# Delta rule: convolution built in PSUM, k's squares summed by ScalarE, identity added by VectorE, decay from a constant stationary with log g in two parts

### Which function is being tuned?

```python
mixed = silu(causal_depthwise_conv(qkv, conv_weight))   # 4 taps along the sequence
q = l2norm(q) * 128 ** -0.5
k = l2norm(k)                                           # x * rsqrt(sum(x * x) + 1e-6)
g = -exp(A_log) * softplus(a + dt_bias)
beta = sigmoid(b)
for t in range(512):                                    # state: 128 x 128 for each value head
    state = state * exp(g[t])
    delta = (v[t] - k[t] @ state) * beta[t]
    state = state + outer(k[t], delta)
    out[t] = q[t] @ state
out = out * rsqrt(mean(out * out) + 1e-6) * norm_weight * silu(z)
x = x + out @ W_out
```

### What does the change do?

The convolution's first product is made by ScalarE in place in the bank that the projection came in (`pb(q)` and so on), with the last tap. VectorE adds the three other taps there, ScalarE's tanh and VectorE's gate read it, and the bank goes to its next use after the gate. The k block's squares are no longer summed over partitions by TensorE: ScalarE squares the transposed k with `accum_out`, four instructions of 128 columns. In N, the product with the identity that ScalarE's copy had followed is left out, and VectorE adds `ut` while it evicts. D has the constant matrix `later` as its stationary operand, and log g, split into a rounded part and a rest (LOGH, LOGL), is multiplied into the moving one by GpSimd; two products of 512 columns for each half take the place of four of 128. `ORDER` is rewritten on all four engines.

```diff
-                link(nc.vector.tensor_scalar(part(LOGG), ln, -1.0, None, ALU.mult))
+                link(nc.vector.tensor_scalar(lgh[:, :, :], ln, -1.0, None, ALU.mult))
+                link(nc.vector.tensor_copy(part(LOGH), lgh[:, :, :].bitcast(F32)))
+                link(nc.vector.scalar_tensor_tensor(part(LOGL), ln, -1.0, lgh[:, :, :].bitcast(F32), ALU.mult, ALU.subtract))
...
-    cv = sb("cv", [P, 2, BATCH, P])
+    v2 = sb("v2", [P, 2, BATCH, P])
     th = sb("th", [P, 2, BATCH, P])
     k2 = sb("k2", [P, BATCH, P])
-    sq = sb("sq", [P, 2, BATCH, P])
-    v2 = sq
+    sq = sb("sq", [P, BATCH, P])
...
+    gd = sb("gd", [P, 2, HU, P], F32R)
+    later = sb("later", [P, P], F32R)
...
-    READER = {"q": ("raw_ready", 1), "k": ("raw_ready", 2), "v0": ("raw_ready", 3), "v1": ("raw_ready", 4),
+    READER = {"q": ("gated", 1), "k": ("gated", 2), "v0": ("gated", 3), "v1": ("gated", 4),
...
                        [(wh[:, k, off:off + P], wl[:, k, off:off + P], tok(xh, k), tok(xl, k)) for k in range(KT)]
                        ).then_inc(M["pm_mm"].handle, 1)
         elif name == "sum":
-            M["squared"].wait(pe, s.k, 2)
+            M["squared"].wait(pe, s.k)
             bank_free(pe, s, name)
-            for j in range(2):
-                for b in range(BATCH):
-                    m = nc.tensor.matmul(pb("sum")[:, j * BATCH + b:j * BATCH + b + 1], sq[:, j, b, :], core.ones[:, 0:1],
-                                         start=True, stop=True)
+            for b in range(BATCH):
+                m = nc.tensor.matmul(pb("sum")[:, b:b + 1], sq[:, b, :], core.ones[:, 0:1], start=True, stop=True)
             m.then_inc(M["pm_mm"].handle, 1)
...
             for h in halves:
                 M["gm_ready"].wait(pe, s.k, h + 1)
                 M["p_ready"].wait(pe, s.k - 1, F_AT + h + 1)
-                for u in range(HU * h, HU * h + HU):
-                    m = nc.tensor.matmul(b3(xbank[h])[:, u - HU * h, :], gm[:, u, :], core.incl, start=True, stop=True)
-                m.then_inc(M["d_mm"].handle, 1)
+                M["later_ready"].wait(pe, 0)
+                nc.tensor.matmul(b3(xbank[h]), later[:, :], gd[:, 0, :, :], start=True, stop=False)
+                nc.tensor.matmul(b3(xbank[h]), later[:, :], gd[:, 1, :, :], start=False, stop=True
+                                 ).then_inc(M["d_mm"].handle, 1)
         elif name == "KK":
             M["kc_ready"].wait(pe, s.k)
             M["gated"].wait(pe, s.k, 1)
             for h in halves:
-                M["u_next"].wait(pe, s.k - 1, U_FULL + h + 1)
+                M["u_ready"].wait(pe, s.k - 1, h + 1)
                 for j in range(HB):
...
             for h in halves:
                 M["p_ready"].wait(pe, s.k, F_AT + h + 1)
                 M["u_next"].wait(pe, s.k, U_FULL)
-                nc.tensor.matmul(b3(ybank[h]), core.ident_h, ut[:, hs(h), :], start=True, stop=False)
                 for u in range(HU):
                     m = nc.tensor.matmul(b3(ybank[h])[:, u, :], pm[:, HU * h + u, :], ut[:, HU * h + u, :],
-                                         start=False, stop=u == HU - 1)
+                                         start=True, stop=True)
                 m.then_inc(M["u_mm"].handle, 1)
...
 
             blk = ("q0", "k0", "v00", "v10").index(name)
             M["raw_ready"].wait(act, s.k, blk + 1)
-            M["halo_ready"].wait(act, s.k, blk + 1)
             M["fact_ready"].wait(act, s.head)
-            M["gated"].wait(act, s.k if blk >= 2 else s.k - 1, (blk - 2) % BLKS + 1)
-            M["tanh_ready"].wait(act, s.k if blk >= 2 else s.k - 1, (blk - 2) % BLKS + 1)
-            nc.scalar.activation(cv[:, blk % 2, :, :], raw[:, blk, :, 0:P], ACT.Copy, scale=tap(s.par, blk, 0)
-                                 ).then_inc(M["tap_ready"].handle, 1)
+            y = b3(pb(list(USE)[blk]))
+            nc.scalar.activation(y, y, ACT.Copy, scale=tap(s.par, blk, TAPS - 1)).then_inc(M["tap_ready"].handle, 1)
         elif name in ("qt", "kt_", "v0t", "v1t"):
             blk = ("qt", "kt_", "v0t", "v1t").index(name)
...
                 M["gated"].wait(act, s.k, blk - 1)
             else:
                 M["z_ready"].wait(act, s.k - 1, blk + 1)
-            nc.scalar.activation(th[:, blk % 2, :, :], cv[:, blk % 2, :, :], ACT.Tanh, scale=0.5
+            nc.scalar.activation(th[:, blk % 2, :, :], b3(pb(list(USE)[blk])), ACT.Tanh, scale=0.5
                                  ).then_inc(M["tanh_ready"].handle, 1)
-        elif name in ("sqq", "sqk"):
-            j = ("sqq", "sqk").index(name)
-            M["gated"].wait(act, s.k, j + 1)
-            M["pm_mm"].wait(act, s.k - 1, USE["vt0"] + 1 + j)
-            src = kq[:, s.ring, :, 1, :] if j == 0 else k2[:, :, :]
-            nc.scalar.activation(sq[:, j, :, :], src, ACT.Square).then_inc(M["squared"].handle, 1)
+        elif name == "sqq":
+            M["gated"].wait(act, s.k, 1)
+            M["k_sums"].wait(act, s.k - 1)
+            nc.scalar.activation(sq[:, :, :], kq[:, s.ring, :, 1, :], ACT.Square).then_inc(M["squared"].handle, 1)
+        elif name == "sqk":
+            M["pm_mm"].wait(act, s.k, USE["kt"] + 1)
+            M["rk_own"].wait(act, s.k - 1)
+            for b in range(BATCH):
+                m = nc.scalar.activation(sq[:, b, :], b3(pb("kt"))[:, b, :], ACT.Square, accum_out=ssq[:, 1, b:b + 1])
+            m.then_inc(M["k_sums"].handle, 1)
         elif name in ("z0", "z1"):
...
-            for h in halves:
-                M["u_mm"].wait(act, s.k, N_AT + h + 1)
-                M["dl_mm"].wait(act, s.chain, h + 1)
-                nc.scalar.activation(u1[:, s.two, hs(h), :], b3(ybank[h]), ACT.Copy).then_inc(M["u_next"].handle, 1)
         elif name in ("W0", "W1"):
...
             M["raw_ready"].wait(dve, s.k, blk + 1)
             M["halo_ready"].wait(dve, s.k, blk + 1)
             M["fact_ready"].wait(dve, s.head)
-            y = cv[:, blk % 2, :, :]
+            y = b3(pb(list(USE)[blk]))
             own = M["conv_own"]
             for j in (halves if len(halves) == 1 else range(1, TAPS)):
                 if j > 1:
                     own.wait(dve, s.k, (TAPS - 2) * blk + j - 1)
-                m = nc.vector.scalar_tensor_tensor(y, raw[:, blk, :, j:j + P], tap(s.par, blk, j), y, ALU.mult, ALU.add)
+                m = nc.vector.scalar_tensor_tensor(y, raw[:, blk, :, j - 1:j - 1 + P], tap(s.par, blk, j - 1), y,
+                                                   ALU.mult, ALU.add)
                 m.then_inc((own if j < TAPS - 1 else M["conv_ready"]).handle, 1)
         elif name in ("qg", "kg", "v0g", "v1g"):
...
+                M["pm_mm"].wait(dve, s.k - 1, USE["vt0"] + blk - 1)
             dst = (kq[:, s.ring, :, 1, :], k2[:, :, :], v2[:, 0, :, :], v2[:, 1, :, :])[blk]
 
-            nc.vector.scalar_tensor_tensor(dst, th[:, blk % 2, :, :], 1.0, cv[:, blk % 2, :, :],
+            nc.vector.scalar_tensor_tensor(dst, th[:, blk % 2, :, :], 1.0, b3(pb(list(USE)[blk])),
                                            ALU.add, ALU.mult).then_inc(M["gated"].handle, 1)
         elif name == "sum":
             M["pm_mm"].wait(dve, s.k, USE["sum"] + 1)
-            M["rk_ready"].wait(dve, s.k - 1)
-            nc.vector.tensor_copy(ssq[:, :, :], pb(name)[:, 0:2 * BATCH].rearrange("p (j b) -> p j b", j=2)
-                                  ).then_inc(M["sums_read"].handle, 1)
+            M["qe_ready"].wait(dve, s.k - 1)
+            nc.vector.tensor_copy(ssq[:, 0, :], pb(name)[:, 0:BATCH]).then_inc(M["sums_read"].handle, 1)
         elif name in ("z0", "z1"):
             h = int(name[1])
...
                 M["p_mm"].wait(dve, s.k, F_AT + h + 1)
                 nc.vector.tensor_tensor(pm[:, hs(h), :], b3(xbank[h]), tile_of(core.ident, HU), ALU.add
                                         ).then_inc(M["p_ready"].handle, 1)
+        elif name == "N":
+            for h in halves:
+                M["u_mm"].wait(dve, s.k, N_AT + h + 1)
+                M["dl_mm"].wait(dve, s.chain, h + 1)
+                nc.vector.tensor_tensor(u1[:, s.two, hs(h), :], b3(ybank[h]), ut[:, hs(h), :], ALU.add
+                                        ).then_inc(M["u_ready"].handle, 1)
         elif name == "ks":
             M["fact_ready"].wait(dve, s.head)
...
             m.then_inc(M["halo_ready"].handle, 1)
         elif name == "sum":
             M["sums_read"].wait(pool, s.k)
+            nc.gpsimd.tensor_scalar(qe[:, s.qe, :], ssq[:, 0, :], 1e-6 * P * P, 4e-6 * 1e-6 * P * P, ALU.mult, ALU.add
+                                    ).then_inc(M["qe_ready"].handle, 1)
+        elif name == "rk":
+            M["k_sums"].wait(pool, s.k)
             M["kt_ready"].wait(pool, s.k - 1)
-
             nc.gpsimd.tensor_scalar(rk[:, :], ssq[:, 1, :], 4e-6, None, ALU.add).then_inc(M["rk_own"].handle, 1)
-            M["rk_own"].wait(pool, s.k, 1)
-
-            nc.gpsimd.tensor_scalar(qe[:, s.qe, :], ssq[:, 0, :], 1e-6 * P * P, 4e-6 * 1e-6 * P * P, ALU.mult, ALU.add
```

(75 more changed lines are left out.)

### What does the profiler show before the change?

One profiled execution on the slowest core, in us unless ns is written; L12 is line 12 of the kernel. 1 busy time (PEld: TensorE's weight loads), 2 busy tenths in 40 slices (PEclk: granted clock), 3 DMA queues, 4 the chain that ended last, 5 costly groups with the idle time before them and its releaser, 6 DMA issues. The chain is left out here.

```text
span 4673.5 us, 115874 instructions
## 1 busy us (share of the span) xinstructions
PE 4148.2 (89%) x45686; PEld 3356.3 (72%) x45686; DVE 3319.4 (71%) x5289; ACT 1940.2 (42%) x4141; POOL 2393.6 (51%) x2355
## 2 busy tenths in 40 slices
PE   4899899999999999999999997799996788699999
PEld 3777777777777777777777776588885444478887
DVE  3788888888888888888888886555554555455565
ACT  2445555555555555555555453222221333222232
POOL 1566666666666666666666665243433111233442
PEclk9899999999999999999999998899997798799999
DMA  1000000000000000000000000222210000122221
GB/s 43 2 11 11 2 11 11 2 11 11 2 11 11 2 11 11 4 9 11 11 2 11 2 2 19 66 86 88 86 61 32 1 1 1 47 77 88 87 74 62
DMA packets 61302, 127.70 MB, mean 27 GB/s; under 512 B 12376, under 2 KB 17368, under 8 KB 58592
## 3 DMA queue, kind: packets, MB, share of 16 engines
q1 hardware_dynamic: 60768, 120.29, 8.2%
HBM read 117.09 MB, written 3.16 MB: 26 GB/s over the span
## 5 line engine op out<-in xcount | busy, mean ns | idle before, releaser
L837 DVE SCALAR_TENSOR_TENSOR d_cv<-d_raw,d_tabk,d_cv 128x512 f32<-128x512 f32 x768 | 814.7, 1061 | 212.2 <-ACT d_cv L738 180.3
L1518 POOL TENSOR_TENSOR f_il<-f_a,f_ih 128x512 fp32r<-128x512 f32 x264 | 341.4, 1295 | 787.2 <-ACT f_ih L1438 787.2
L1477 ACT ACTIVATE f_th<-f_bank 128x512 f32<-128x512 f32 x264 | 157.8, 598 | 807.6 <-PE f_bank L228 807.5
L1560 DVE SCALAR_TENSOR_TENSOR f_a<-f_th,f_bank 128x512 f32<-128x512 f32 x264 | 181.6, 688 | 403.0 <-ACT f_th L1477 403.0
L228 PE MATMUL f_bank<-f_xh,f_guh 128*128 128x512 f32 x1024 | 414.3, 405 | 0.0
L228 PE MATMUL f_bank<-f_xl,f_guh 128*128 128x512 f32 x1024 | 410.8, 401 | 0.0
L228 PE MATMUL f_bank<-f_xh,f_gul 128*128 128x512 f32 x1024 | 408.9, 399 | 0.0
L1399 PE MATMUL f_bank<-f_dph,f_ih 128*128 128x256 f32 x1024 | 292.3, 285 | 29.5 <-POOL f_il L1518 29.5
L1053 POOL TENSOR_TENSOR d_st<-d_st,d_tabk 128x512 f32<-128x512 f32 x96 | 121.4, 1265 | 374.2 <-issue 360.2
L747 ACT ACTIVATE d_th<-d_cv 128x512 f32<-128x512 f32 x256 | 159.4, 623 | 363.0 <-DVE d_cv L837 362.9
L1399 PE MATMUL f_bank<-f_dph,f_il 128*128 128x256 f32 x1024 | 292.9, 286 | 0.0
(11 more groups left out here) (300 smaller groups left out, 12350.5 us busy)
## 6 DMA issues: line engine op xcount, KB each, us to landing
f_wb<-f_held SPq DMA_DIRECT2D x512, 128.0 KB, 3.0
f_gur<-in_gu SPq DMA_DIRECT2D x16, 1024.0 KB, 6.0
a_wr<-in_w SPq DMA_DIRECT2D x16, 768.0 KB, 4.2
f_dpr<-in_dp SPq DMA_DIRECT2D x16, 512.0 KB, 7.1
a_wor<-in_wout SPq DMA_DIRECT2D x16, 256.0 KB, 4.5
x<-in_x SPq DMA_DIRECT2D x1, 2048.0 KB, 8.3
f_wb<-f_held SPq DMA_DIRECT2D x8, 256.0 KB, 3.8
out_x<-x SPq DMA_DIRECT2D x1, 2048.0 KB, 7.5
```

The source lines that it names most:

```text
L837: m = nc.vector.scalar_tensor_tensor(y, raw[:, blk, :, j:j + P], tap(s.par, blk, j), y, ALU.mult, ALU.add)
L1477: nc.scalar.activation(th[:, u.n % 2, :], bank[u.n % 2][:, :], ACT.Tanh, scale=0.5).then_inc(M["th"].handle, 1)
L1518: nc.gpsimd.tensor_tensor(il[:, u.n % 3, :], a3[:, u.n % 2, :], ih[:, u.n % 3, :].bitcast(F32), ALU.subtract).then_inc(M["il"].handle, 1)
L1560: nc.vector.scalar_tensor_tensor(a1[:, two, :], th[:, two, :], 1.0, bank[two][:, :], ALU.add, ALU.mult).then_inc(M["a1"].handle, 1)
```

### How fast was the old version?

| | before |
|---|---|
| median of three runs | 4666.87 us (4658.53 to 4671.6) |
| profiled execution, its own time | 4675.18 us |
| profiled execution, span | 4673.5 us |
| TensorE matmul busy over the span | 4148.2 us (89%) |
| VectorE busy over the span | 3319.4 us (71%) |
| GpSimd busy over the span | 2393.6 us (51%) |
| ScalarE busy over the span | 1940.2 us (42%) |
| mean granted clock of TensorE | 0.923 of full speed |

### What was predicted before the run?

TensorE was taken to set the pace, VectorE close behind. 2.3 us a step less on TensorE over 64 steps, 147 us, gave 4520 us; 25 us less idle time gave 4495 us, range 4400 to 4610.

### Did it help?

New time over old: 0.9616, so faster.

The kernel after takes 4490.22 us (median of four runs, 4482.72 to 4497.49), against 4669.24 us before in the same runs: a ratio of 0.9616, 95% interval 0.9586 to 0.9645. That is 179 us less. The profiled execution took 4482.72 us, its span is 4481.0 us, and the mean granted clock rose from 0.923 to 0.948.

A forecast was written before the change was run, and what follows sets the result against it.

The forecast's parts named there:

- the sum behind it: Whole kernel: 64 x 2.3 = 147 us less gives 4520 us, and 25 us of idle time less gives 4495 us.
- TensorE's removed work: TensorE in the delta rule: about 2.3 us a step less, 64 x 2.3 = 147 us.
- the relief of VectorE: VectorE: 3.2 us a step net; with the new order, about 0.4 us a step of TensorE's idle time goes, 25 us.
- the engine that sets the pace: Delta rule: TensorE, busy 919 of 1000 us, sets the pace; VectorE, busy 834, stands close behind and feeds it.
- 0.96 for the sums: TensorE's sums of squares: 2.0 us a step, half of those products go, 1.0 us forecast.
- 0.76 for the identity: TensorE's identity product in N goes: 3.8 us for five steps, 0.76 us a step forecast.
- 3.2 us a step were forecast: VectorE: convolution frees 4.6 us a step, two additions of N bring 1.4 us back, 3.2 us net.
- The operations of the convolution: VectorE's twelve convolution operations: 683 ns with one tensor in PSUM instead of 1068, freeing 4.6 us a step.
- TensorE's idle time: TensorE: 81 us idle in 25 steps, 3.2 us a step, stays except for about 0.4 us a step.
- five steps in 200 us: Delta rule: five steps fit in 200 us, so a step takes 40 us, with 64 steps.
- the decay's new form: TensorE: four products of 390 ns cost 1.6 instead of 2.1 us a step; GpSimd has room for two more multiplications.
- The rival: Projection banks held longer become the longest loop: a step grows 1.5 us, 4763 us; chance of slower by over 0.3%: 0.13.

### Why the time was forecast right, and the reason wrong

The forecast was 4495 us and 4490.22 us were measured, which is luck: the sum behind it doesn't hold. It priced TensorE's removed work at 147 us, which was worth far less beside the rest, and the relief of VectorE at 25 us, which was worth far more.

The main cause of the gain is the convolution's accumulator in PSUM, and what it does is relieve VectorE. Of two kernels with the new order that both had the decay's old form, the one with the accumulator in SBUF took 4702.01 us and the one with it in PSUM 4471.01: 231 us. VectorE is busy 35.2 us a step in the first and 31.9 us in the second. The other parts count less, or against the change.

- The forecast took TensorE for the engine that sets the pace, and so 2.3 us a step less on it for 147 us. This is the step that failed. The products are gone as priced (about 2.0 us a step by the two traces: 0.96 for the sums, 0.76 for the identity, 0.23 for the decay, where 0.5 was forecast). But with the sums of k and the identity product left out of the kernel before and nothing moved, the time was 0.9996 of before: TensorE just waited longer. Put back into the kernel after they cost 35 us, not the 111 us that 64 x 1.74 us would make. A busy share of 92% was taken for the pace. About half of the drop in TensorE's busy time was clock, which comes below.
- VectorE was taken to stand behind TensorE, so that relieving it gives only 25 us of idle time. The size of the relief was near, in part by luck: 3.2 us a step were forecast, 3.5 measured (35.9 to 32.4 us), but the twelve convolution operations gave 3.9 instead of 4.6 us, and the four gates gave 0.7 us that the forecast didn't count. What it is worth was mis-sized. A cut of 2.2 us a step of VectorE's work in the kernel before, with one tap left out for all but one column, gained 96 us, where 1.74 us of TensorE's work gained nothing. 2.7 us a step added to VectorE in the kernel after, by doing each gate twice, cost 339 us, though VectorE is idle for 7.6 us a step there. That idle time isn't slack: each engine goes through a fixed list, and VectorE's idle time lies where it waits for others, not where others wait for it.
- The operations of the convolution were to take 683 ns with one tensor in PSUM instead of 1068. Measured: 746 ns. The form with both tensors in SBUF isn't slow in itself. All 768 operations of the convolution before and after, by shortest, median and longest in ns:

```profile
L837 DVE SCALAR_TENSOR_TENSOR d_cv<-d_raw,d_tabk,d_cv x768: 701/753/1780, 94.9 to 2832.9; 128x512 f32<-128x512 f32 x192
```

```profile
L835 DVE SCALAR_TENSOR_TENSOR a_bank<-d_raw,d_tabk,a_bank x768: 668/749/758, 94.3 to 2642.2; 128x512 f32<-128x512 f32 x192
```

  The medians are equal. What PSUM takes away is the tail up to 1780 ns. The timeline of the kernel before (start, us, instruction) shows where it comes from:

```profile
1078.90 1.28 DVE L884 TENSOR_TENSOR d_gm<-d_gm,d_kqm 128x512 f32<-128x512 f32 x2
...
1079.66 3.35 POOL L1021 TENSOR_TENSOR d_bh<-d_gm,cf 128x512 f16<-128x512 f32 x2 [0.63 <-DVE d_gm L884]
...
1080.10 3.45 DVE L837 SCALAR_TENSOR_TENSOR d_cv<-d_raw,d_tabk,d_cv 128x512 f32<-128x512 f32 x2
...
1083.10 0.37 PE L569 MATMUL a_bank<-ch,d_bh 32*32 32x32 f16 x32 [1.13 <-POOL d_bh L1021]
...
1083.47 0.68 DVE L936 TENSOR_TENSOR d_qs<-a_bank,d_tabk 128x512 f32<-128x512 f32 x1
```

  Two operations of the convolution take 3.45 us while GpSimd makes `bh`, and GpSimd's two take 3.35 us, where the shortest of each are 0.70 and 1.26 us. Together they fill 3.89 us; one after the other, at VectorE's median of 0.753 and GpSimd's shortest of 1.257, they would need 4.02 us. So it looks as if they took turns. This is what the Trainium skill, "SBUF — State Buffer", section "Who interferes with whom", states: a VectorE instruction with two SBUF inputs contends with a GpSimd instruction that reads SBUF, and one with at most one SBUF input doesn't, outside the perf modes that use two ports. The trace agrees, with 1780 against 758 ns for the longest.

  TensorE waits for that `bh` ahead of E, 1.13 us here, up to 3.6 us, 1.8 us in the mean. At its shortest, GpSimd's pair would be ready 0.84 us earlier, so contention explains at most half of the mean wait (an estimate). And the gain of 231 us did not come through this wait, since the new order had removed it already. `bh` in the kernel before, and with the new order, the decay's old form and the accumulator in SBUF (the run of 4702.01 us):

```profile
L1021 POOL TENSOR_TENSOR d_bh<-d_gm,cf 128x512 f16<-128x512 f32 x46 | 76.7, 1687 | 32.1 <-DVE d_gm L884 32.1
```

```profile
L1026 POOL TENSOR_TENSOR d_bh<-d_gm,cf 128x512 f16<-128x512 f32 x45 | 63.1, 1403 | 36.9 <-DVE d_gm L882 36.9
```

  In the kernel after it takes 1297 ns. In the run of 4702.01 us TensorE waits for `bh` only 2.7 us in 1000. It waits for VectorE there, above all for `d_tp` (31.0 us, up to 1.7 us, against 14.7 us and up to 0.6 us with the accumulator in PSUM). Its timeline shows the convolution right ahead of `d_tp` in VectorE's list:

```profile
1078.09 2.94 DVE L837 SCALAR_TENSOR_TENSOR d_cv<-d_raw,d_tabk,d_cv 128x512 f32<-128x512 f32 x2
...
1080.95 0.41 DVE L887 TENSOR_TENSOR d_tp<-a_bank,ch 128x256 f16<-128x256 f32 x1
...
1081.41 0.37 PE L584 MATMUL a_bank<-d_tp,d_bh 32*32 32x32 f16 x32 [1.71 <-DVE d_tp L887]
```

  Two operations of the convolution take 2.94 us instead of twice 0.75, `d_tp` comes that much later, and TensorE stands still for 1.71 us. With the accumulator in PSUM VectorE is ready first: ahead of `d_tp` it waits for TensorE in all 64 steps. GpSimd is busy for less too with the accumulator in PSUM (23.4 us a step instead of 27.1), and how much of the 231 us is owed to that rather than to VectorE's shorter operations was not separated.
- What the sum left out is TensorE's clock. It was at half (1.2 GHz) for 5.3 us a step before and 1.4 us after. In the kernel before it fell, for one, near the end of a wait of 3.6 us for `bh`. These are three stretches around it (bounds, length, busy PE, PEld, DVE, ACT, POOL, clock, DMA):

```profile
1034.60:1038.20 3.60, 0.03 (x1) 0.01 (x1) 3.47 (x4) 0.20 (x1) 3.31 (x2) 0.92 0.00 0
1038.20:1041.80 3.60, 3.58 (x47) 3.56 (x48) 3.51 (x7) 1.16 (x3) 0.00 (x0) 0.50 0.00 0
1055.40:1058.80 3.40, 3.40 (x117) 2.50 (x116) 2.78 (x6) 1.39 (x3) 3.24 (x6) 1.00 0.02 5
```

  The Trainium skill, "TensorE: Matmul & The Clock Gate", section "Terms", puts the penalty of throttled time at that time times (1 - K/N), where K of every N clock pulses are let through; that is half of it here. TensorE's busy time agrees roughly: it fell by 3.7 us a step, of which about 2.0 us are the products, and the other 1.7 us stand beside 3.9 us less at half, whose half is 1.95. The kernel's time needn't follow: with TensorE's wait ahead of E filled by idle products in the kernel before, half clock fell by 28 us in 1000 and the time was 0.9998 of before. How much of the 231 us the clock carries, with half clock for 6.0 us a step against 0.4, was not tried.
- TensorE's idle time was to stay but for 0.4 us a step. It grew from 3.5 to 4.1 us a step. Counting five steps in 200 us was too coarse as well: a step took 43.1 us, not 40.
- The forecast gave the decay's new form 0.5 us a step less on TensorE, 32 us, and room on GpSimd for two more multiplications. TensorE's part was mis-sized: 1.82 instead of 2.05 us a step, since the first of its two products takes 518 ns and not 390. With the old form back the kernel took 4471.01 us, 19 us less than the kernel after by the medians and 12 us by the ratios, so the form brings nothing, and whether it costs anything is within the noise.
- The rival, that the two banks held through the convolution become the longest loop, didn't come true: in 25 steps TensorE waits 5.6 us for the gate of q that frees the first bank, and 7.6 us for the gates of v.
- The new order wasn't a help of its own: with it and the old computation, but N evicted by VectorE, the kernel took 4813.01 us, 150 us more than before. With the convolution in PSUM it could not be replaced by the old one as it is, in which TensorE projects v0 ahead of E while VectorE's gate of q, which would free the bank, stands behind a step that needs E; so the gain of the convolution's place under the old order wasn't tried. The single steps add up along one path only: order and N's eviction +150, sums and identity out -111, convolution -231, decay +19 us. The products are worth 111 us on that path, where they pay their full 1.74 us a step, 35 us beside the convolution in PSUM and nothing in the kernel before. Which of them "brings" how much depends on what is there already.

### What carries over to other kernels?

Where several engines run fixed lists against each other, don't price a change by the engine with the highest busy share: ask for which engine the others wait, and test it by taking a little work from each engine in turn. An elementwise operation whose mean is well above its median deserves a look at what GpSimd does at that moment, and at who waits behind it in VectorE's list; moving one of two SBUF inputs to PSUM took both engines out of each other's way here. And a forecast that meets the time isn't yet a reason that is right.

### What did the runs show of the hardware?

An operation of VectorE on 128 x 4 elements with two inputs in SBUF took 702 ns in the mean while one tap of the convolution was cut to that size. The 36 of its 256 operations beside which GpSimd did nothing took 226 to 229 ns, the other 220 took 767 ns in the mean: cutting an operation's size doesn't free it from GpSimd. The full-size operation never took more than 753 ns in the kernel before where GpSimd did nothing beside it, and up to 1780 ns where it did. Added VectorE work came back twofold (2.7 us a step added, 5.3 us measured), and half clock went from 1.4 to 8.4 us a step with it, though TensorE's longest single wait in that stretch was 1.7 us.
